# Mixture-of-experts stage of a decoder kernel: hidden activations made already turned, the expert weights as the held operand

## The chip, the cores and the metric

The kernel runs on one core of a Trainium2 chip. The metric is the device time of one launch in microseconds (us), as the median of several runs. Engines: PE is TensorE's matmuls, PEld its loads of weights (the operand that is held in the array), DVE is VectorE, ACT is ScalarE, POOL is GpSimd, SP is SyncE, from whose queue the transfers of this stage are issued.

## The reference, cut to what matters

Four decoder layers over x of shape (16, 128, 256), each with an attention, a cross attention and a feed-forward part. The last part, the feed-forward of layer 3, is a mixture of experts with a shared expert:

```python
E, K = (32, 4); F, FS = (176, 704); CAP = 32
probs = softmax(x @ Wr); topw, topi = top_k(probs, K)
...
xe = zeros((E, CAP, h)).at[sel, posc].add(x[tok] * valid)     # 32 tokens at most for each expert
g = silu(einsum('ech,ehf->ecf', xe, Wg))
u = einsum('ech,ehf->ecf', xe, Wu)
ye = einsum('ecf,efh->ech', g * u, Wd)
y_pair = ye[sel, posc] * (w * valid)
out = shared.at[tok].add(y_pair)
```

h is 256. All of it is in f32.

## The kernel before, in words

`build_program` runs thirteen stages one after another, with a barrier of all engines between them. The last, `L3_ffn`, has three parts, each with its own block of instruction streams and a barrier behind it: the router (L3r), which gathers the tokens of each expert by matmuls with a one-hot matrix into `xeT` (channels on the partitions, 32 experts x 32 places along the free axis); the experts (L3e), about which this document is; and the combining part with the shared expert (L3c), which loads its own weights when the experts' memory is free.

In L3e the 32 experts are taken in 8 groups of `PER` = 4. Four experts of `CAP` = 32 places fill 128 partitions. Per group:

- `hidden(g)`: for each half k of the 256 channels and each expert j a matmul whose held operand is xeT of that expert (128 channels x 32 places) and whose streamed operand is the gate's and the up-projection's weights side by side, 2 x 176 = 352 columns. `tile_position=(0, j * CAP)` puts the four experts into four column tiles of the array, and their results onto four quarters of the partitions of one PSUM bank: places on the partitions, F along the free axis.
- ScalarE takes silu of the first 176 columns (`act_g`), VectorE multiplies by the other 176 (`gu`, padded with zeros to 256 columns).
- `turn(g)`: two transposes on TensorE turn gu, so that F stands on the partitions; ScalarE copies them to `guT`.
- `down(g)`: with guT as the held operand (32 places) and the rows of Wd streamed (256 columns), again in four column tiles, over two chunks of F: 128 and F1 = 48 (`wd0`, `wd1`; the unused rows of wd1 are zero).
- VectorE copies the result to `ye`.

The order on TensorE is hidden(0), hidden(1), and then for each g: turn(g), hidden(g + 2), down(g). Banks, `act_g`, `gu` and `guT` are double. Semaphores: `made` (hidden done), `silu_ready`, `gu_ready`, `gu_turned`, `guT_ready`, `out_made` (down done), `out_ready` (bank copied).

The weights lie in SBUF in `SLOTS` = 7 slots. `load_group` issues four transfers a group from SP's queue; the first seven groups are issued during the router's part, and the eighth when down(0) has ended (`out_made`). At the start of L3e, `gu` is cleared by VectorE (`cleared`), for which TensorE waits.

A matmul in f32 shows as two records of load and two of matmul in the trace; a transpose as one of each. In L3c, line 3753 (a function also named hidden) is a matmul with weights held, 128 or 64 columns wide, and 128 tokens streamed. In the router, line 208 stands for `project` with `wr` (32 columns streamed) and `wse` (1 column), tokens held. Line 2350 belongs to layer 2's cross attention. Line 191 is `turn_tensor`.

Of the kernel before, what the change touches and what calls it, by code (L numbers as in the profile page):

```python
# [7 lines left out]
ALU = mybir.AluOpType  # L8
ACT = mybir.ActivationFunctionType
# [5 lines left out]
B, S, D = 16, 128, 256  # L15
C = D // 128
# [638 lines left out]
class Heads:  # L655
# [10 lines left out]
    SLOTS = 4  # L666
# [2775 lines left out]
def L3_ffn(kit, out):  # L3442
# [9 lines left out]
    with ExitStack() as ctx:  # L3452
# [10 lines left out]
        experts = ExitStack()  # L3463
        wx = Phase(kit, experts, "L3w")
        SLOTS = GROUPS - 1
        wgu = wx.sb("wgu", [128, SLOTS, PER, C, 2, F])
        wd0, wd1 = wx.sb("wd0", [128, SLOTS, PER, D]), wx.sb("wd1", [128, SLOTS, PER, D])
        group_loaded = [wx.sem(f"group_loaded{g}") for g in range(GROUPS)]
        wd1_cleared = wx.sem("wd1_cleared")

        def load_group(sp, g):
            e, i = slice(g * PER, (g + 1) * PER), g % SLOTS
            for n, name in enumerate(("L3_ffn_Wg", "L3_ffn_Wu")):
                sp.dma_start(wgu[:, i, :, :, n, :], dram[name][e].rearrange("e (k p) f -> p e k f", p=128)).then_inc(group_loaded[g], 16)
# [157 lines left out]

        with ExitStack() as inner:
            x = Phase(kit, inner, "L3e")
            act_g, gu = x.sb("act_g", [128, 2, F]), x.sb("gu", [128, 2, 2 * 128])
            guT = x.sb("guT", [128, 2, 2, 128])
            cleared, made, silu_ready, gu_ready, gu_turned, guT_ready, out_made, out_ready = (
                x.sem(n) for n in ("cleared", "made", "silu_ready", "gu_ready", "gu_turned", "guT_ready", "out_made", "out_ready"))
            hidden_bank, out_bank, turn_bank = (bank[0], bank[2]), (bank[1], bank[3]), (bank[4], bank[5])
            block = inner.enter_context(nc.Block())  # L3640

            @block.sync
            def _(sp):
                for g in range(SLOTS, GROUPS):
                    sp.wait_ge(out_made, g - SLOTS + 1)
                    load_group(sp, g)

            @block.tensor
            def _(pe):
                def hidden(g):  # L3650
                    pe.wait_ge(group_loaded[g], 64)
                    if g >= 2:
                        pe.wait_ge(gu_ready, g - 1)
                    for k in range(C):
                        for j in range(PER):
                            at = (g * PER + j) * CAP
                            last = pe.matmul(hidden_bank[g % 2][j * CAP:(j + 1) * CAP, 0:2 * F], xeT[:, k, at:at + CAP],
                                             wgu[:, g % SLOTS, j, k, :, :].rearrange("p n f -> p (n f)"),
                                             start=(k == 0), stop=(k == C - 1), tile_position=(0, j * CAP))
                    last.then_inc(made, 1)  # L3660

                def turn(g):
                    pe.wait_ge(gu_ready, g + 1)
                    if g >= 2:
                        pe.wait_ge(guT_ready, g - 1)
                    turn_tensor(kit, pe, turn_bank[g % 2], gu[:, g % 2, :], 2).then_inc(gu_turned, 1)

                def down(g):
                    pe.wait_ge(guT_ready, g + 1)
# [8 lines left out]
                pe.wait_ge(cleared, 1)  # L3678
                hidden(0)
                hidden(1)  # L3680
                for g in range(GROUPS):
                    turn(g)
                    if g + 2 < GROUPS:
                        hidden(g + 2)
                    down(g)

            @block.scalar
            def _(act):
                def silu(g):
                    act.wait_ge(made, g + 1)  # L3690
                    if g >= 2:
                        act.wait_ge(gu_ready, g - 1)
                    act.activation(act_g[:, g % 2, :], hidden_bank[g % 2][:, 0:F], ACT.Silu).then_inc(silu_ready, 1)

                silu(0)
                for g in range(GROUPS):
                    if g + 1 < GROUPS:
                        silu(g + 1)
                    act.wait_ge(gu_turned, g + 1)
                    if g >= 2:  # L3700
                        act.wait_ge(out_made, g - 1)
                    act.copy(guT[:, g % 2, :, :], turn_bank[g % 2][:, 0:256]).then_inc(guT_ready, 1)

            @block.vector
            def _(dve):
                def multiply(g):
                    dve.wait_ge(silu_ready, g + 1)
                    if g >= 2:
                        dve.wait_ge(gu_turned, g - 1)
                    dve.tensor_tensor(gu[:, g % 2, 0:F], act_g[:, g % 2, :], hidden_bank[g % 2][:, F:2 * F], ALU.mult).then_inc(gu_ready, 1)  # L3710

                dve.memset(gu[:, :, :], 0.0).then_inc(cleared, 1)
                dve.wait_ge(cleared, 1)
                multiply(0)
                for g in range(GROUPS):
                    if g + 1 < GROUPS:
                        multiply(g + 1)
                    dve.wait_ge(out_made, g + 1)
                    dve.tensor_copy(ye[:, g, :], out_bank[g % 2][:, 0:D]).then_inc(out_ready, 1)

        experts.close()

        with ExitStack() as inner:
# [273 lines left out]
```

## Time and profile before

| | us |
|---|---|
| median of 3 runs | 4000.31 (3997.57 to 4006.46) |
| the profiled execution, its own time | 4000.31 |
| its span, first to last instruction | 3998.5 |
| mean granted TensorE clock over the span | 0.912 |
| PE busy | 3305.6 (83%) |
| DVE busy | 2605.5 (65%) |
| ACT busy | 1760.2 (44%) |
| stage L3e, first weight load to the end of the last down | 3740.60 to 3764.81 |

A granted clock of 1.0 is 2.4 GHz and 0.5 is 1.2 GHz. The ends of matmuls are modelled, so that a busy PE says that it has work, not that its array streams at its peak. In rows of TensorE, "128*32 128x352" is: 128 rows and 32 columns of the array in use, and an operand of 128 partitions x 352 elements. The stage in question is 24 of 3998.5 us, so the head of the profile can't show it; its own stretch has to be read.

### The profile page before, as it was taken

How to read it: one execution, taken by the hardware profiler on the slowest of the kernel's cores; microseconds unless marked ns; L12 is line 12 of the kernel's file. 1: busy time of each engine (PE TensorE's matmuls, PEld its weight loads, DVE VectorE, ACT ScalarE, POOL GpSimd, SP SyncE). 2: the span in 40 equal slices, each digit the busy share in tenths (PEclk: the TensorE clock that was granted, in tenths of full speed). 3: DMA queues.
4: the chain of work that ended last, by engine and by line, in shares of the span. 5: the costliest groups of instructions: out<-in, count | busy, mean ns of one | idle time of the engine just before them, and what ended most of it. 6: DMA issues, size and time to landing. Idle time of an engine off the chain costs nothing. (4 is left out here: it accounts for less than half of the span.)

```text
span 3998.5 us, 78563 instructions
## 1 busy us (share of the span) xinstructions
PE 3305.6 (83%) x29008; PEld 2382.2 (60%) x29008; DVE 2605.5 (65%) x6900; ACT 1760.2 (44%) x3965; POOL 112.0 (3%) x129
## 2 busy tenths in 40 slices
PE   7899999444787988988898897487997789877899
PEld 6566665211565666656665665266886767654488
DVE  6555555688686777776767676776885168667433
ACT  2244344577345666666666665133333244331111
POOL 3000000000000000000000000000010000000000
PEclk9899999655898999999999999698777999898899
DMA  2000000000400000000000001100000000006100
GB/s 93 29 22 18 20 22 8 1 0 0 153 22 4 1 1 3 1 1 3 1 1 1 3 1 33 59 0 12 16 16 1 0 1 0 15 28 158 44 10 11
DMA packets 85652, 81.16 MB, mean 20 GB/s; under 512 B 12528, under 2 KB 78705, under 8 KB 84849
## 3 DMA queue, kind: packets, MB, share of 16 engines
q1 hardware_dynamic: 84288, 77.68, 6.4%
q8 instruction: 125, 2.05, 0.2%
q10 hardware_dynamic: 1200, 1.11, 0.1%
q14 instruction: 39, 0.31, 0.0%
HBM read 76.67 MB, written 2.11 MB: 20 GB/s over the span
## 5 line engine op out<-in xcount | busy, mean ns | idle before, releaser
L3085 PE MATMUL bank<-L1w_w,L1x_xqT 128*128 128x512 f32 x640 | 304.3, 599 | 2.1 <-DVE L1x_xqT L3340 2.1
L3148 PE MATMUL bank<-L1w_wp,L1x_catT 128*128 128x256 f32 x1024 | 244.0, 381 | 12.0 <-ACT L1x_catT L3256 12.0
L3346 DVE TENSOR_REDUCE L1x_ssq<-L1x_square 128x4 f32<-128x512 f32 x192 | 131.6, 685 | 148.0 <-ACT L1x_square L3218 143.7
L1046 DVE TENSOR_REDUCE L0x_top<-bank 128x4 f32<-128x512 f32 x256 | 159.1, 684 | 104.0 <-PE bank L972 100.9
L1031 ACT ACTIVATE L0x_P<-bank,L0x_level 128x512 f32<-128x512 f32 x256 | 155.1, 689 | 155.2 <-PE bank L992 155.2
L3250 ACT ACTIVATE L1x_cat<-bank,L1x_osum 128x128 f32<-128x128 f32 x512 | 146.4, 369 | 170.4 <-DVE L1x_osum L3377 170.4
L3148 PEld LDWEIGHTS bank<-L1w_wp,L1x_catT 128*128 128x128 f32 x1024 | 186.8, 190 | 49.2 <-ACT L1x_catT L3256 15.0
L3133 PE MATMUL bank<-L1x_v,L1x_PT 128*128 128x129 f32 x1024 | 147.2, 286 | 65.6 <-ACT L1x_PT L3245 65.6
L3107 PEld LDWEIGHTS bank<-ident,L1x_hat 128*128 128x128 f32 x768 | 91.2, 143 | 151.7 <-DVE L1x_hat L3356 115.3
L3228 ACT ACTIVATE L1x_hatT<-bank,L1w_affine 128x512 f32<-128x512 f32 x192 | 148.7, 775 | 70.6 <-PE bank L3107 68.5
L3218 ACT ACTIVATE L1x_square<-bank 128x512 f32<-128x512 f32 x192 | 115.6, 602 | 133.8 <-PE bank L3085 133.8
L3133 PEld LDWEIGHTS bank<-L1x_v,L1x_PT 128*128 128x128 f32 x1024 | 124.0, 191 | 81.1 <-ACT L1x_PT L3245 46.2
L3085 PEld LDWEIGHTS bank<-L1w_w,L1x_xqT 128*128 128x128 f32 x640 | 114.0, 192 | 97.6 <-issue 90.9
L3107 PE MATMUL bank<-ident,L1x_hat 128*128 128x128 f32 x768 | 118.5, 281 | 62.9 <-DVE L1x_hat L3356 62.9
L888 DVE TENSOR_TENSOR x_sb<-x_sb,bank 128x256 f32 (+1 forms) x112 | 47.0, 420 | 188.9 <-PE bank L208 186.4
L191 PE MATMUL bank<-ident,xn 128*128 128x128 f32 x320 | 72.4, 311 | 110.0 <-DVE xn L183 40.7
L3239 ACT ACTIVATE L1x_square<-bank,L1x_top 128x128 f32<-128x128 f32 x512 | 150.6, 407 | 0.0
L3115 PE MATMUL bank<-L1x_hatT 128*128 128x128 f32 x1024 | 142.4, 288 | 0.0
L957 PE MATMUL bank<-L0x_mask,ident 32*32 32x512 f32 x2048 | 134.3, 608 | 6.7 <-issue 6.7
L3356 DVE TENSOR_TENSOR L1x_hat<-bank,L1x_inv 128x512 f32<-128x512 f32 x192 | 132.8, 692 | 9.3
L3384 DVE TENSOR_TENSOR L1x_cat<-L1x_cat,L1w_smooth 128x512 f32<-128x512 f32 x128 | 88.7, 693 | 76.7 <-ACT L1x_cat L3250 76.7
L3115 PEld LDWEIGHTS bank<-L1x_hatT 128*128 128x128 f32 x1024 | 133.2, 205 | 0.0
(648 smaller groups left out, 7799.5 us busy)
## 6 DMA issues: line engine op xcount, KB each, us to landing
L0x_mask<-in_maskrows SPq DMA_DIRECT2D x16, 512.0 KB, 3.2
L3w_wgu<-in_L_ffn_Wg SPq DMA_DIRECT2D x8, 704.0 KB, 8.7
L3w_wgu<-in_L_ffn_Wu SPq DMA_DIRECT2D x8, 704.0 KB, 10.4
L1w_wp<-in_L_xattn_wproj SPq DMA_DIRECT2D x1, 4096.0 KB, 30.1
L3x_ctxT<-in_ctxT SPq DMA_DIRECT2D x32, 128.0 KB, 2.1
L3w_wd<-in_L_ffn_Wd SPq DMA_DIRECT2D x8, 512.0 KB, 9.3
L0x_ctxT<-in_ctxT SPq DMA_DIRECT2D x16, 128.0 KB, 2.8
L1w_w<-in_L_xattn_wq SPq DMA_DIRECT2D x1, 2048.0 KB, 9.2
```

Of the source, the lines that this page charges most:

```text
L957: pe.matmul(self.work_bank[r][32 * c:32 * c + 32, :], self.kit.ident[rows, rows], mask[rows, c, :].unsqueeze(1).to_broadcast([32, 4, 128]) ...
L1031: act.activation(self.P[:, i % 2, r, :], self.work_bank[r][:, :], ACT.Exp, bias=self.level[:, :]).then_inc(self.p_ready.sem, 1)
L1046: dve.tensor_reduce(self.top[:, s, 16 * c + 4 * r:16 * c + 4 * r + 4], self.work_bank[r][:, :].rearrange("p (h k) -> p h k", h=4), X, ALU.max,
L3085: last = pe.matmul(made_bank[n % 4][:, :], inputs(SOURCE[n], k), w[:, k, 4 * n:4 * n + 4, :], start=(k == 0), stop=(k == C - 1))
L3107: last = pe.transpose(flip_bank[n % 2][:, j * 128:(j + 1) * 128], hat[:, n % 2, j * 128:(j + 1) * 128], kit.ident[:, :])
L3115: last = pe.matmul(made_bank[m % 2][:, j * 128:(j + 1) * 128], hatT[:, q, :], hatT[:, k, :], start=True, stop=True)
L3133: last = pe.matmul(mix_bank[j // 2][:, (j % 2) * (d + 1):(j % 2 + 1) * (d + 1)], PT[:, m % 2, j * 128:(j + 1) * 128], v[:, g, :], start=Tr ...
L3148: last = pe.matmul(y_bank[:, 0:D], catT[:, j, :], wp[:, 4 * m + j, :], start=(m == 0 and j == 0), stop=(m == MG - 1 and j == 3))
L3228: act.activation(hatT[:, 4 * n:4 * n + 4, :], flip_bank[n % 2][:, :], ACT.Identity, scale=affine[:, 0, KIND[n]:KIND[n] + 1], bias=affine[: ...
L3239: last = act.activation(P[:, m % 2, j * 128:(j + 1) * 128], made_bank[m % 2][:, j * 128:(j + 1) * 128], ACT.Exp, bias=top[:, 4 * m + j:4 * ...
L3250: last = act.activation(cat[:, j * d:(j + 1) * d], mix_bank[j // 2][:, (j % 2) * (d + 1):(j % 2) * (d + 1) + d], ACT.Copy, scale=osum[:, j ...
L3356: dve.tensor_tensor(hat[:, n % 2, :].rearrange("p (h e) -> p h e", h=4), made_bank[n % 4][:, :].rearrange("p (h e) -> p h e", h=4), part.u ...
```

## The change

The gate's and the up-projection's weights get a tile each (`wg`, `wu`) in place of `wgu`, filled by the same transfers. In `hidden(g)` the operands trade places: for each of the two weights, each chunk of F (128 and 48 columns), each expert j and each half k, the weights are held and 32 places of xeT are streamed. The result has F on the partitions and stands in a 32-column strip of the bank: gate chunk 0, gate chunk 1, up chunk 0, up chunk 1, 128 columns each. silu and the product run in two instructions each, for the two chunks, and write `gu` directly in the form that down takes as held operand. `turn`, `guT`, its copy and two semaphores go. The order on TensorE becomes hidden(0), and for each g: hidden(g + 1), down(g). The copy of the result to `ye` moves from VectorE to ScalarE.

```diff
@@ L3_ffn: weights
-        wgu = wx.sb("wgu", [128, SLOTS, PER, C, 2, F])
+        wg, wu = (wx.sb(n, [128, SLOTS, PER, C, F]) for n in ("wg", "wu"))
...
-            for n, name in enumerate(("L3_ffn_Wg", "L3_ffn_Wu")):
-                sp.dma_start(wgu[:, i, :, :, n, :], dram[name][e].rearrange("e (k p) f -> p e k f", p=128)).then_inc(group_loaded[g], 16)
+            sp.dma_start(wg[:, i], dram["L3_ffn_Wg"][e].rearrange("e (k p) f -> p e k f", p=128)).then_inc(group_loaded[g], 16)
+            sp.dma_start(wu[:, i], dram["L3_ffn_Wu"][e].rearrange("e (k p) f -> p e k f", p=128)).then_inc(group_loaded[g], 16)
@@ L3e: tiles
-            act_g, gu = x.sb("act_g", [128, 2, F]), x.sb("gu", [128, 2, 2 * 128])
-            guT = x.sb("guT", [128, 2, 2, 128])
+            act_g, gu = x.sb("act_g", [128, 2, 2, 128]), x.sb("gu", [128, 2, 2, 128])
@@ L3e: TensorE
-                    for k in range(C):
-                        for j in range(PER):
-                            at = (g * PER + j) * CAP
-                            last = pe.matmul(hidden_bank[g % 2][j * CAP:(j + 1) * CAP, 0:2 * F], xeT[:, k, at:at + CAP],
-                                             wgu[:, g % SLOTS, j, k, :, :].rearrange("p n f -> p (n f)"),
-                                             start=(k == 0), stop=(k == C - 1), tile_position=(0, j * CAP))
+                    for s, w in enumerate((wg, wu)):
+                        for f, (f0, fn) in enumerate(((0, 128), (128, F1))):
+                            for j in range(PER):
+                                col = (2 * s + f) * 128 + j * CAP
+                                at = (g * PER + j) * CAP
+                                for k in range(C):
+                                    last = pe.matmul(hidden_bank[g % 2][0:fn, col:col + CAP], w[:, g % SLOTS, j, k, f0:f0 + fn],
+                                                     xeT[:, k, at:at + CAP], start=(k == 0), stop=(k == C - 1))
                     last.then_inc(made, 1)
 
-                def turn(g):
-                    pe.wait_ge(gu_ready, g + 1)
-                    if g >= 2:
-                        pe.wait_ge(guT_ready, g - 1)
-                    turn_tensor(kit, pe, turn_bank[g % 2], gu[:, g % 2, :], 2).then_inc(gu_turned, 1)
+                pe.wait_ge(cleared, 1)
+                hidden(0)
+                for g in range(GROUPS):
+                    if g + 1 < GROUPS:
+                        hidden(g + 1)
+                    pe.wait_ge(gu_ready, g + 1)
                     if g >= 2:
                         pe.wait_ge(out_ready, g - 1)
                     for f, wd in enumerate((wd0, wd1)):
                         for j in range(PER):
-                            last = pe.matmul(out_bank[g % 2][j * CAP:(j + 1) * CAP, 0:D], guT[:, g % 2, f, j * CAP:(j + 1) * CAP],
-                                             wd[:, g % SLOTS, j, :], start=(f == 0), stop=(f == 1), tile_position=(0, j * CAP))
+                            last = pe.matmul(out_bank[g % 2][j * CAP:(j + 1) * CAP, 0:D], gu[:, g % 2, f, j * CAP:(j + 1) * CAP], wd[:, g % SLOTS, j, :],
+                                             start=(f == 0), stop=(f == 1), tile_position=(0, j * CAP))
                     last.then_inc(out_made, 1)
...
@@ L3e: ScalarE
-                    act.activation(act_g[:, g % 2, :], hidden_bank[g % 2][:, 0:F], ACT.Silu).then_inc(silu_ready, 1)
+                    act.activation(act_g[:, g % 2, 0, :], hidden_bank[g % 2][:, 0:128], ACT.Silu)
+                    act.activation(act_g[0:F1, g % 2, 1, :], hidden_bank[g % 2][0:F1, 128:256], ACT.Silu).then_inc(silu_ready, 1)
...
-                    act.wait_ge(gu_turned, g + 1)
-                    if g >= 2:
-                        act.wait_ge(out_made, g - 1)
-                    act.copy(guT[:, g % 2, :, :], turn_bank[g % 2][:, 0:256]).then_inc(guT_ready, 1)
+                    act.wait_ge(out_made, g + 1)
+                    act.copy(ye[:, g, :], out_bank[g % 2][:, 0:D]).then_inc(out_ready, 1)
@@ L3e: VectorE
-                    dve.tensor_tensor(gu[:, g % 2, 0:F], act_g[:, g % 2, :], hidden_bank[g % 2][:, F:2 * F], ALU.mult).then_inc(gu_ready, 1)
+                    dve.tensor_tensor(gu[:, g % 2, 0, :], act_g[:, g % 2, 0, :], hidden_bank[g % 2][:, 256:384], ALU.mult)
+                    dve.tensor_tensor(gu[0:F1, g % 2, 1, :], act_g[0:F1, g % 2, 1, :], hidden_bank[g % 2][0:F1, 384:512],
+                                      ALU.mult).then_inc(gu_ready, 1)
```

## Rows read from the trace of the kernel before

**Rows 1.** The page's head: the span, then each engine's busy time.
```profile
span 3998.5 us, 78563 instructions
...
PE 3305.6 (83%) x29008; PEld 2382.2 (60%) x29008; DVE 2605.5 (65%) x6900; ACT 1760.2 (44%) x3965; POOL 112.0 (3%) x129
```

**Rows 2.** Windows of the expert stage (its first line names the columns).
```profile
core 0: us, PE busy (x) PEld busy (x) DVE busy (x) ACT busy (x) POOL busy (x), PEclk, DMA share, GB/s
...
3738.90:3745.70 6.80, 5.10 (x33) 1.63 (x34) 0.82 (x2) 1.71 (x3) 0.00 (x0) 0.50 0.01 4
...
3745.70:3766.20 20.50, 18.19 (x240) 7.92 (x239) 5.20 (x15) 5.10 (x15) 0.00 (x0) 1.00 0.39 107
```

**Rows 3.** Waits, 3740 to 3766: who <- whom: total us, times, longest.
```profile
DVE L3f_ye L3719 <- PE bank L3674: 14.2, 8, 2.0
...
PEld bank L3657 <- DMA L3w_wd<-in_L_ffn_Wd: 0.2, 1, 0.2
```

**Rows 4.** Timeline of the stage: start us, us, engine, line, op, form, count, idle before.
```profile
3740.60 4.92 PE L3657 MATMUL bank<-L3w_wgu,L3f_xeT 128*32 128x352 f32 x32 [5.30 <-DVE L3e_gu L3712]
...
3745.45 0.29 PEld L191 LDWEIGHTS bank<-ident,L3e_gu 128*128 128x128 f32 x2 [1.13 <-issue]
...
3748.12 0.20 PEld L191 LDWEIGHTS bank<-ident,L3e_gu 128*128 128x128 f32 x2 [0.41 <-issue]
...
3748.81 0.13 PEld L3657 LDWEIGHTS bank<-L3w_wgu,L3f_xeT 128*32 128x32 f32 x4 [0.17 <-issue]
...
3749.11 0.13 PEld L3657 LDWEIGHTS bank<-L3w_wgu,L3f_xeT 128*32 128x32 f32 x4 [0.17 <-issue]
...
3750.67 0.20 PEld L191 LDWEIGHTS bank<-ident,L3e_gu 128*128 128x128 f32 x2 [0.41 <-issue]
...
3761.84 1.07 PE L3674 MATMUL bank<-L3w_wd,L3e_guT 128*32 128x256 f32 x16 [0.46 <-ACT L3e_guT L3702]
...
3762.84 0.20 PEld L191 LDWEIGHTS bank<-ident,L3e_gu 128*128 128x128 f32 x2 [0.41 <-issue]
...
3763.74 1.07 PE L3674 MATMUL bank<-L3w_wd,L3e_guT 128*32 128x256 f32 x16 [0.46 <-ACT L3e_guT L3702]
```

**Rows 5.** The chain that ended last, 3730 to 3790: start us, us, what.
```profile
3767.85 6.96 DMA L3c_wsd<-in_L_ffn_Wsd
```

**Rows 6.** Timeline, two stretches of the router stage (half clock, then full).
```profile
3629.54 0.97 PEld L208 LDWEIGHTS bank<-L3r_wr,xnT 128*128 128x128 f32 x4
...
3697.97 0.53 PEld L208 LDWEIGHTS bank<-L3r_wr,xnT 128*128 128x128 f32 x4
```

**Rows 7.** Tile L3r_wse: duration ns min/median/max, first and last start us, forms.
```profile
L208 PEld LDWEIGHTS bank<-L3r_wse,xnT x64: 192/192/333, 3618.1 to 3720.4; 128*128 128x128 f32 x64
```

**Rows 8.** Line 3657 (same columns).
```profile
L3657 PEld LDWEIGHTS bank<-L3w_wgu,L3f_xeT x128: 106/110/177, 3740.6 to 3759.4; 128*32 128x32 f32 x128
...
L3657 PE MATMUL bank<-L3w_wgu,L3f_xeT x128: 459/459/795, 3740.6 to 3759.7; 128*32 128x352 f32 x128
```

**Rows 9.** Groups by form: busy us, mean ns, idle before us.
```profile
L3753 PEld LDWEIGHTS bank<-xnT,L3c_wsg 128*64 128x64 f32 x64 | 6.6, 136 | 1.9
```

**Rows 10.** Windows elsewhere (columns as in rows 2).
```profile
2776.30:2779.80 3.50, 3.01 (x28) 2.92 (x28) 3.40 (x7) 2.14 (x4) 1.90 (x1) 0.99 0.02 5
...
2779.80:2786.60 6.80, 6.06 (x28) 4.99 (x28) 6.15 (x21) 2.42 (x5) 0.00 (x0) 0.50 0.13 39
...
3622.80:3636.50 13.70, 12.42 (x32) 7.23 (x32) 10.93 (x44) 1.07 (x5) 0.00 (x0) 0.50 1.16 291
```

**Rows 11.** Timeline from 2776.3 (columns as in rows 4).
```profile
2776.25 1.87 PEld L2350 LDWEIGHTS bank<-L2x_v,L2x_Cm 128*128 128x128 f32 x16
```

**Rows 12.** Groups by line of the expert stage, 3740 to 3766 (columns as in rows 9).
```profile
L3702 ACT COPY L3e_guT<-bank 128x256 f32<-128x256 f32 x8 | 3.0, 373 | 7.0 <-PE bank L191 6.8
...
L3710 DVE TENSOR_TENSOR L3e_gu<-L3e_act_g,bank 128x176 f32<-128x176 f32 x8 | 2.6, 330 | 5.1 <-ACT L3e_act_g L3693 5.1
...
L3693 ACT ACTIVATE L3e_act_g<-bank 128x176 f32<-128x176 f32 x8 | 2.5, 318 | 10.0 <-PE bank L3657 10.0
```

**Rows 13.** Tile L3w_wgu: its transfers (columns as in rows 7), and their time to landing.
```profile
L3474 SPq DMA_DIRECT2D L3w_wgu<-in_L_ffn_Wu x8: 577/2244/3209, 3616.3 to 3748.7; - x8
...
DMA to landing us min/median/max: 4.6/9.0/11.2
```

More of the change, by code:

```diff
@@ L3634, in L3_ffn @@
             x = Phase(kit, inner, "L3e")
-            act_g, gu = x.sb("act_g", [128, 2, F]), x.sb("gu", [128, 2, 2 * 128])
-            guT = x.sb("guT", [128, 2, 2, 128])
-            cleared, made, silu_ready, gu_ready, gu_turned, guT_ready, out_made, out_ready = (
-                x.sem(n) for n in ("cleared", "made", "silu_ready", "gu_ready", "gu_turned", "guT_ready", "out_made", "out_ready"))
-            hidden_bank, out_bank, turn_bank = (bank[0], bank[2]), (bank[1], bank[3]), (bank[4], bank[5])
+            act_g, gu = x.sb("act_g", [128, 2, 2, 128]), x.sb("gu", [128, 2, 2, 128])
+            cleared, made, silu_ready, gu_ready, out_made, out_ready = (
+                x.sem(n) for n in ("cleared", "made", "silu_ready", "gu_ready", "out_made", "out_ready"))
+            hidden_bank, out_bank = (bank[0], bank[2]), (bank[1], bank[3])
             block = inner.enter_context(nc.Block())
@@ L3653, in hidden @@
                         pe.wait_ge(gu_ready, g - 1)
-                    for k in range(C):
-                        for j in range(PER):
-                            at = (g * PER + j) * CAP
-                            last = pe.matmul(hidden_bank[g % 2][j * CAP:(j + 1) * CAP, 0:2 * F], xeT[:, k, at:at + CAP],
-                                             wgu[:, g % SLOTS, j, k, :, :].rearrange("p n f -> p (n f)"),
-                                             start=(k == 0), stop=(k == C - 1), tile_position=(0, j * CAP))
-                    last.then_inc(made, 1)
-                def turn(g):
-                    pe.wait_ge(gu_ready, g + 1)
-                    if g >= 2:
-                        pe.wait_ge(guT_ready, g - 1)
-                    turn_tensor(kit, pe, turn_bank[g % 2], gu[:, g % 2, :], 2).then_inc(gu_turned, 1)
-                def down(g):
-                    pe.wait_ge(guT_ready, g + 1)
+                    for s, w in enumerate((wg, wu)):
[6 more added lines that the diff above has]
+                                                     xeT[:, k, at:at + CAP], start=(k == 0), stop=(k == C - 1))
+                    last.then_inc(made, 1)
+                pe.wait_ge(cleared, 1)
[3 more added lines that the diff above has]
+                        hidden(g + 1)
+                    pe.wait_ge(gu_ready, g + 1)
                     if g >= 2:
@@ L3673, in down @@
                         for j in range(PER):
-                            last = pe.matmul(out_bank[g % 2][j * CAP:(j + 1) * CAP, 0:D], guT[:, g % 2, f, j * CAP:(j + 1) * CAP],
-                                             wd[:, g % SLOTS, j, :], start=(f == 0), stop=(f == 1), tile_position=(0, j * CAP))
+                            last = pe.matmul(out_bank[g % 2][j * CAP:(j + 1) * CAP, 0:D], gu[:, g % 2, f, j * CAP:(j + 1) * CAP], wd[:, g % SLOTS, j, :],
+                                             start=(f == 0), stop=(f == 1), tile_position=(0, j * CAP))
                     last.then_inc(out_made, 1)
[L3678 to L3685, printed above, removed]
             @block.scalar
@@ L3698, in _ @@
                         silu(g + 1)
-                    act.wait_ge(gu_turned, g + 1)
-                    if g >= 2:
-                        act.wait_ge(out_made, g - 1)
-                    act.copy(guT[:, g % 2, :, :], turn_bank[g % 2][:, 0:256]).then_inc(guT_ready, 1)
+                    act.wait_ge(out_made, g + 1)
+                    act.copy(ye[:, g, :], out_bank[g % 2][:, 0:D]).then_inc(out_ready, 1)
             @block.vector
             def _(dve):
-                def multiply(g):
+                dve.memset(gu[:, :, :, :], 0.0).then_inc(cleared, 1)
+                dve.wait_ge(cleared, 1)
+                for g in range(GROUPS):
                     dve.wait_ge(silu_ready, g + 1)
                     if g >= 2:
-                        dve.wait_ge(gu_turned, g - 1)
-                    dve.tensor_tensor(gu[:, g % 2, 0:F], act_g[:, g % 2, :], hidden_bank[g % 2][:, F:2 * F], ALU.mult).then_inc(gu_ready, 1)
[L3712 to L3719, printed above, removed]
+                        dve.wait_ge(out_made, g - 1)
+                    dve.tensor_tensor(gu[:, g % 2, 0, :], act_g[:, g % 2, 0, :], hidden_bank[g % 2][:, 256:384], ALU.mult)
+                    dve.tensor_tensor(gu[0:F1, g % 2, 1, :], act_g[0:F1, g % 2, 1, :], hidden_bank[g % 2][0:F1, 384:512],
+                                      ALU.mult).then_inc(gu_ready, 1)
         experts.close()
```

## Prediction, made before the changed kernel was run

> **What bounds the kernel now.** I read the page's head and its clock line first [rows 1]: one core, TensorE busy 83% of the span, no other engine near that. But the diff touches one stage of 24 us near the end, so what counts is what ends last there. The window table [rows 2] gives the stage: TensorE is busy 18.2 of the 20.5 us from 3745.7 on, VectorE 5.2 and ScalarE 5.1, and the granted clock is 0.5 until 3745.7 and 1.0 after it. The table of who waits for whom [rows 3] says the same from the other side: VectorE waits 14.2 us for `bank` (TensorE's result of down), and TensorE's largest wait for a transfer is 0.2 us. In the timeline [rows 4] one group of four experts repeats every 2.55 us at the full clock: two transposes, hidden of group g+2, down of group g. The stage runs from the first load at 3740.60 to the end of the last down at 3764.81: 24.2 us. After it nothing on TensorE overlaps: stage L3c issues its own loads when the expert stage has ended and waits about 7 us for them [rows 5]. So a microsecond more here is a microsecond more in the kernel.
>
> **How the work on TensorE changes.** One f32 matmul of the code is two records. Now hidden(g) is 16 records, each with 32 columns of weights held (tokens) and 352 streamed, four column tiles side by side; four of them take 0.295 us at the full clock (loads at 3748.81 and 3749.11; 0.295 before rounding, as 352 columns are half the 0.59 of half clock) [rows 4] and 0.59 at half ((4.92 - 0.79)/7). After the change hidden(g) is 2 weights x 2 chunks of F x 4 experts x 2 halves of D = 32 matmuls = 64 records: 32 that hold 128 columns, 32 that hold 48, all streaming only 32 columns, with no tiles side by side. They are loads of weights with a sliver of matmul each. The two transposes a group, the guT copy and their waits go away. Down stays as it is.
>
> **The price of a record.** The nearest rows are the router's `wr` matmuls, 128 columns held and 32 streamed: four loads in 0.53 us at the full clock and in 0.97 at half [rows 6], one lasting 0.192 or 0.333 [rows 7], so (0.53 - 0.192)/3 = 0.112 us each and (0.97 - 0.333)/3 = 0.213. The `wse` ones, which stream 1 column, have the same pace, so it is the load that sets it. For 48 columns there is no row; it lies between 32 and 64 columns, whose loads last 0.110 and 0.136 us against 0.192 for 128 at full clock, 0.177 (32) against 0.333 (128) at half [rows 7 to 9]: 0.85 and 1.63 ns a column. So 0.112 - 80 x 0.00085 = 0.044 us, and 0.213 - 80 x 0.00163 = 0.083 at half. Bounds: the streaming of 32 columns alone (0.59 x 32/352 = 0.053 at half) and the 128-column price (0.213).
>
> **Switches.** When the held shape changes, TensorE empties first. In [rows 4] the load of the transposes starts at 3762.84, 0.07 us before the modelled end of the down matmuls before it (3762.91); at half clock it is 3745.45 against 3745.52, 0.07 too. A modelled matmul of 352 columns lasts 0.459 at full and 0.795 at half [rows 8], which is its streaming plus 0.166 or 0.208. With 32 columns a switch costs 0.027 + 0.166 - 0.07 = 0.12 us at full, 0.053 + 0.208 - 0.07 = 0.19 at half, behind the last load. hidden(g) has four blocks of 16 records (128, 48, 128, 48 wide) and so four switches; bounds are nothing and twice that. Down's own switch is in its 1.00 us (3761.84 to 3762.84); at half, four passes of 256 columns at 0.427 and 0.20 for first load and emptying are 1.91.
>
> **The clock decides the sum.** The stage is entered at half clock, after 5.3 us in which TensorE waited for VectorE [rows 2, 4]. Now it rises at 3745.7, after 352-column streams back to back. What does it do under loads with little streaming? The stretch from 2776.3 shows it [rows 10, 11]: it is mostly records of line 2350, 128 columns held and 17 streamed, every 0.112 us ((1.87 - 0.192)/15), loads busy 2.92 and matmuls "busy" 3.01 of 3.5 us, no long gap; at its end the granted clock goes from 1.0 to 0.5 and stays there for the next 6.8 us with TensorE busy 6.06. At 3622.8 to 3636.5, half clock, 12.42 of 13.7 us busy with gaps between streams, it doesn't rise either [rows 10]. A busy row of TensorE is thus no sign of the full level; little streaming is followed by 1.2 GHz. After the change, at half clock, a 128-wide block streams 32 columns in 0.053 of each 0.213 us; only down, 1.7 of some 12 us, streams densely. I take half clock all through.
> The Trainium skill ("TensorE: Matmul & The Clock Gate", LDWEIGHTS) gives a load as its columns divided by 1.2 ns, with no term for the clock. The rows at full clock agree (0.112), those at half (0.213) don't. By that rule the 1.2 GHz sum would be 2 x (16 x 0.107 + 16 x 0.053 + 0.38) + 1.91 = 7.8 us a group and the kernel 4038 us, an estimate from that page.
>
> **The sum.** Per group at half clock: 2 x (16 x 0.213 + 16 x 0.083 + 2 x 0.19) + 1.91 = 2 x (3.41 + 1.33 + 0.38) + 1.91 = 12.15 us. Eight groups less the last emptying: 97.1 us where 24.2 stand now, +72.9.
>
> **What I cost at nothing.** ScalarE has two silus and the copy of ye, at most 2 x 0.318 + 0.373; VectorE two products, at most 2 x 0.330 [rows 12]; both lie beside 12 us of TensorE. PE queues hidden(g+1) ahead of down(g), so gu of g is ready long before; behind each wait on `gu_ready` stands only work of TensorE that needs it. At the end silu(7) and multiply(7) (at most 1.3 us and some 0.2 for handing over) lie beside down(6), 1.91 us; were down at full clock, 0.5 us would show once. ScalarE waiting on `out_made` holds up only silu(g+2), whose input comes later. Group 7's loads wait on SP for down(0), which now ends near 3763 instead of 3748; they land at most 11.2 us after issue [rows 13], and hidden(7) starts near 3824, so 50 us of cover remain. The transfers read the same rows of F and put them in other places. The first seven groups are issued from 3616 on [rows 13], well ahead. The memset of gu has 512 elements as before. L3c starts at half clock as now and may find the full level up to a few us earlier or later: +-2 us, in the range.
> The profiled execution took 4000.31 us, which is also the median of the three, and its span is 3998.5: 4000.3 + 72.9 = 4073.2 us.
>
> **Rivals.**
> A. The full clock after all. Continuous work lifts it as it does now, 5.1 us after the start. For it: the present stage does just that, and no gap of note remains. Against: the stretch at 2776.3 [rows 10]. A group is 2 x (16 x 0.112 + 16 x 0.044 + 2 x 0.12) + 1.00 = 6.5 us, eight are 51.8, 2.5 more for the start at half: +30, 4030 us. That is also what the Trainium skill leads to (same page, "What's actually happening" and "Why this matters for your kernels": sustained activity releases the throttle, idle gaps bring it back); the stretch at 2776.3 in this trace contradicts it. Chance 0.12.
> B. The clock goes up for part of the time, after down passes. About midway, 4052 us. Chance 0.05; the range takes it in.
> C. The 48-wide records cost what the 128-wide do (0.213), as if the load were always of the whole array: +0.130 x 32 x 8 = +33, 4106 us. Against: the durations by width [rows 7 to 9]. Chance 0.04. If they cost what a 64-wide one would, 0.109, it is 4080, inside my case.
> D. The other side: successive loads run beside one another, as the column tiles' do (four loads in 0.13 us, each lasting 0.110, so 0.007 apart, [rows 4, 8]). Then hidden has 64 records at about 0.007 us, a group 0.45 + 0.49 + 1.00 = 1.94 us instead of 2.55, the chain of transposes is gone, and the kernel is 5 us faster: 3995. It decides below (2.55 - 1.00 - 0.49)/64 = 0.017 us a record. Against: whole-array loads follow at 0.112 in every row. Chance 0.01.
> E. No change that can be told, because something else sets the stage's end. Nothing waits for a transfer in it but 0.2 us [rows 3]. Chance 0.01.
> F. Loads keep 0.112 us at half clock too, and only the streaming slows. 2 x (16 x 0.112 + 16 x 0.053 + 0.38) + 1.91 = 7.95 us a group, +39, 4040 us. Against: 0.213 [rows 6]. Chance 0.01.
> My forecast has 0.76.
>
> **Numbers.** 4073 us. Unknown prices move it by -8 (48-wide at the streaming bound) or -6 (no switch cost), +7 (64-wide price) or +6 (double switches), +-2 for the next stage's clock: 4059 to 4088. I widen the lower end to 4050 for B; A, C and F stay out: 4050 to 4090. A measurement of this kernel tells about 0.2% (8 us) from no change. Faster 0.01, same 0.01, slower 0.98.
>
> **What would show it.** In the profile after: granted clock 0.5 from the stage's start to its end; 512 records in hidden that stream 32 columns, loads of 128 columns lasting 0.333 us and spaced 0.213, those of 48 lasting about 0.20 and spaced 0.083; a group every 12.2 us; gaps of some 0.2 us at each change of width; ScalarE and VectorE idle for TensorE; no wait for group 7's loads; all before 3740 us unchanged. Wrong it is if the clock reaches 1.0 in the stage (loads of 0.192), or if the 48-wide records are paced like the 128-wide.

## The result, and the profile after

The changed kernel takes 4073.03 us (median of 4, 4070.45 to 4079.12) against 4003.1 before (median of 4): ratio 1.018, 95% interval 1.0167 to 1.0195. The forecast was 4073. The profiled execution has a span of 4068.7 us, 70.2 more than before, and the expert stage alone, from its first weight load to the modelled end of its last down, went from 24.2 us to 94.3 (3739.62 to 3833.89): 70.1 us more. Ahead of it the changed kernel's trace is 1.0 us shorter, behind it 1.1 us longer.

The windows of the stage in the changed kernel, the granted clock (PEclk) being the third number from the end:

```profile
core 0: us, PE busy (x) PEld busy (x) DVE busy (x) ACT busy (x) POOL busy (x), PEclk, DMA share, GB/s
3739.60:3759.50 19.90, 19.88 (x128) 19.38 (x128) 0.47 (x2) 1.02 (x3) 0.00 (x0) 0.50 0.01 2
3759.50:3761.40 1.90, 1.90 (x19) 0.61 (x17) 0.48 (x2) 0.43 (x2) 0.00 (x0) 0.50 0.00 0
3761.40:3833.60 72.20, 72.20 (x500) 62.50 (x496) 2.86 (x12) 5.20 (x19) 0.00 (x0) 0.50 0.11 31
3833.60:3837.00 3.40, 0.29 (x6) 0.00 (x0) 0.41 (x1) 0.37 (x1) 0.00 (x0) 1.00 0.14 26
3837.00:3850.70 13.70, 5.58 (x24) 4.96 (x25) 2.77 (x3) 0.37 (x1) 0.00 (x0) 0.50 0.42 153
```

Where [rows 2] had 0.50 for 5 us and 1.00 for the rest, the clock here is 0.50 for all of the stage but its last 0.3 us, with TensorE "busy" 72.20 of 72.20 us. It rises at 3833.6, in the second of the two down passes that end the stage one behind the other, and then there is nothing left to do. L3c starts at 0.50, as before.

The groups by line and form in the stage (busy us, mean ns, idle before):

```profile
L3659 PEld LDWEIGHTS bank<-L3f_xeT,L3w_wu 128*128 128x128 f32 x128 | 27.9, 330 | 0.5
...
L3673 PE MATMUL bank<-L3w_wd,L3e_gu 128*32 128x256 f32 x128 | 15.1, 630 | 0.0
...
L3659 PE MATMUL bank<-L3f_xeT,L3w_wu 128*48 128x32 f32 x128 | 11.9, 269 | 0.0
...
L3659 PEld LDWEIGHTS bank<-L3f_xeT,L3w_wu 128*48 128x48 f32 x128 | 10.8, 192 | 0.5
...
L3683 ACT ACTIVATE L3e_act_g<-bank 128x128 f32<-128x128 f32 x8 | 2.2, 278 | 76.3 <-PE bank L3659 76.3
L3702 DVE TENSOR_TENSOR L3e_gu<-L3e_act_g,bank 48x128 f32<-48x128 f32 x8 | 2.2, 272 | 0.0
```

A load of 128 columns lasts 330 ns on average, one of 48 columns 192. ScalarE and VectorE need less than 0.3 us an instruction. Down's matmuls last 630 ns where those of 352 columns had a median of 459 in [rows 8]. The timeline of one group, then the same stretch cut at the end of the first 128-wide block:

```profile
3749.57 4.91 PEld L3659 LDWEIGHTS bank<-L3f_xeT,L3w_wg 128*128 128x128 f32 x32
...
3754.54 4.91 PEld L3659 LDWEIGHTS bank<-L3f_xeT,L3w_wu 128*128 128x128 f32 x32
...
3759.52 1.94 PE L3673 MATMUL bank<-L3w_wd,L3e_gu 128*32 128x256 f32 x16
...
3761.38 4.91 PEld L3659 LDWEIGHTS bank<-L3f_xeT,L3w_wg 128*128 128x128 f32 x32 [0.81 <-issue]
...
3761.51 0.37 SPq L3473 DMA_DIRECT2D L3w_wg<-in_L_ffn_Wg  x1
```

```profile
3749.57 3.49 PEld L3659 LDWEIGHTS bank<-L3f_xeT,L3w_wg 128*128 128x128 f32 x16
```

32 records of one weight (128-wide block, 48-wide block) take 4.97 us, down with the emptying behind it 1.86, the group 11.81 (3749.57 to 3761.38) where [rows 4] had 2.55. Inside the 128-wide block a record takes (3.49 - 0.33)/15 = 0.211 us on average, the first two being closer together than the rest. The load of the eighth group is issued at 3761.51, behind down(0).

Waits (total, times, longest) and the transfer in the chain that leads into L3c:

```profile
DVE L3e_gu L3701 <- ACT L3e_act_g L3684: 88.1, 8, 11.3
ACT L3e_act_g L3683 <- PE bank L3659: 76.3, 8, 9.5
...
PEld bank L3659 <- issue: 4.9, 6, 0.8
```

```profile
3836.79 7.82 DMA L3c_wsd<-in_L_ffn_Wsd
```

Both other engines wait for TensorE: ScalarE 76.3 us for it directly, VectorE 88.1 for ScalarE and so for it in turn. TensorE waits for no transfer in the stage; what idles its loads is "issue", 4.9 us in all, which is the emptying behind six down passes, 0.8 us each. The transfer of 7.82 us has its counterpart in [rows 5], 6.96: L3c waits for its loads as before.

### The profile page after: what moved, and what is told of

It is laid out like the page before. It is cut to its first block and busy times, and to the rows that moved or that the text cites. A ratio compares the mean times of both kernels' runs of the same rounds, so it can differ in the third digit from the quotient of the medians.

```text
span 4068.7 us, 79292 instructions
## 1 busy us (share of the span) xinstructions
PE 3377.5 (83%) x29375; PEld 2455.3 (60%) x29376; DVE 2602.7 (64%) x6900; ACT 1760.7 (43%) x3973; POOL 111.9 (3%) x129
## 6 DMA issues: line engine op xcount, KB each, us to landing
L3w_wu<-in_L_ffn_Wu SPq DMA_DIRECT2D x8, 704.0 KB, 10.3
```

## The experiments

Ten further kernels ran. "Stage" is the span of the expert stage in the profile, "group" the time from one group to the next; the median of the kernel before on the same chip stands beside each time. A kernel with a single timed run has no interval; of those the stage in the trace is read, and the time only roughly.

| kernel | us | before, same chip | ratio, interval | stage us | group us |
|---|---|---|---|---|---|
| changed kernel | 4073.0 | 4003.1 | 1.018 (1.0167 to 1.0195) | 94.3 | 11.81 |
| wide0 | 4030.9 | 3998.1 | 1.0083 (1.0066 to 1.01) | 55.6 | 6.63 |
| tri | 4043.0 | 3998.1 | 1.0114 (1.0097 to 1.0131) | 63.1 | 7.38 |
| no48 | 4047.5 | 3998.1 | one run | 70.3 | 8.83 |
| blocks2 | 4067.5 | 3998.1 | one run | 84.9 | 11.53, two of 8.42 and 8.49 |
| after_warm | 4062.7 | 3998.6 | one run | 91.4 | 11.81, one of 9.03 |
| after_dense | 4071.8 | 4002.8 | one run | 87.6 from hidden(0) | 11.81, one of 9.05 |
| tri_best | 4033.2 | 3998.6 | one run | 57.9 | 6.24 at full clock |
| noturn | 3998.5 | 3998.6 | one run | 22.3 | 2.04 |
| before_warm | 3997.2 | 3998.6 | 0.9995 (0.9986 to 1.0004) | 21.8 | 2.55 |
| early_c | 3992.0 | 4002.8 | 0.9978 (0.9967 to 0.9989) | 21.7 | 2.55 |

**wide0: four times the columns in the same records.** Edit to the changed kernel:

```diff
-                                col = (2 * s + f) * 128 + j * CAP
-                                at = (g * PER + j) * CAP
+                                wide = 128 if f == 0 else CAP
+                                first = 0 if f == 0 else j * CAP
+                                col, at = (2 * s + f) * 128 + first, g * 128 + first
...
-    hidden_bank[g % 2][0:fn, col:col + CAP] ... xeT[:, k, at:at + CAP]
+    hidden_bank[g % 2][0:fn, col:col + wide] ... xeT[:, k, at:at + wide]
```

> The changed kernel, but each matmul of the 128-wide blocks streams all 128 places of the group instead of the 32 of its own expert (same 512 records in hidden, same loads; three quarters of what it adds is overwritten, and the result of three experts with it, so the output isn't the reference's). Theory 1 (the expert stage is slow because, with so little streamed, TensorE stays at 1.2 GHz; a 128-wide record is paced by its load, and 128 streamed columns take no longer than that load): the clock rises within the first group, a record takes 0.112 us instead of 0.213, a group about 6.7 us instead of 11.8, the stage about 56 us instead of 94.3, the kernel about 4035 us. Theory 2 (the clock has to do with something else, as with the idle time ahead of the stage, or doesn't matter; records cost what they cost): no faster, and if the streaming comes on top of the load, up to 0.16 x 32 x 8 = 41 us slower.

Windows, and groups by form from 3746 on:

```profile
3740.30:3745.50 5.20, 5.15 (x33) 4.86 (x33) 0.00 (x0) 0.61 (x1) 0.00 (x0) 0.50 0.01 3
3745.50:3796.00 50.50, 50.39 (x609) 43.16 (x608) 3.82 (x16) 6.07 (x24) 0.00 (x0) 1.00 0.16 44
```

```profile
L3660 PE MATMUL bank<-L3f_xeT,L3w_wu 128*128 128x128 f32 x126 | 16.1, 281 | 0.0
L3660 PEld LDWEIGHTS bank<-L3f_xeT,L3w_wu 128*128 128x128 f32 x125 | 14.6, 191 | 0.3
...
L3660 PEld LDWEIGHTS bank<-L3f_xeT,L3w_wu 128*48 128x48 f32 x128 | 6.4, 124 | 1.0
```

TensorE is given more to do and the stage is 38.7 us shorter than the changed kernel's. The clock is up from 3745.5, 128-wide loads last 191 ns instead of 330 and 48-wide ones 124 instead of 192, though their own matmuls are unchanged. A group takes 6.63 us. So the clock is the larger part of the loss. The four times longer streaming is nearly free: at full clock the loads of a 128-wide block follow at 0.112 us with 32 columns streamed (after_dense) and with 128 (here), and only the step from the block's last load to the next block's first is longer, 0.313 us instead of 0.233.

**tri: the same with the right output.** Edit to the changed kernel:

```diff
-                                at = (g * PER + j) * CAP
+                                at, wide = (g * PER + j) * CAP, 128 - j * CAP
...
-    hidden_bank[g % 2][0:fn, col:col + CAP] ... xeT[:, k, at:at + CAP]
+    hidden_bank[g % 2][0:fn, col:col + wide] ... xeT[:, k, at:at + wide]
```

> The changed kernel, but each matmul of hidden streams the places from its own expert to the last of the group: 128, 96, 64 and 32 columns for experts 0 to 3. The later experts overwrite their own strips, so the output stays the reference's. 2.5 times the streamed columns, the same loads. Theory 1: the clock doesn't rise in the first block, but does within the first two or three groups, after a down pass with a 128-wide block behind it; then a group takes 7.3 us, the stage 60 to 75 us instead of 94.3, the kernel near 4046 us. Theory 2: at half clock a group takes 13.9 us, the stage 111 us, the kernel near 4090 us.

```profile
3744.70:3753.20 8.50, 8.44 (x44) 8.28 (x44) 0.01 (x1) 0.63 (x1) 0.00 (x0) 0.50 0.01 2
3753.20:3808.00 54.80, 54.64 (x598) 48.61 (x597) 3.82 (x16) 6.11 (x24) 0.00 (x0) 1.00 0.15 41
```

The stage is 63.1 us, 31.2 less; the kernel stands 44.9 us over the one before on its chip, where the changed kernel stood 69.9 over. The clock rises after 8.5 us, in the first group and before any down, sooner than expected.

**no48: without the 48-wide blocks.** Edit to the changed kernel:

```diff
-                        for f, (f0, fn) in enumerate(((0, 128), (128, F1))):
+                        for f, (f0, fn) in enumerate(((0, 128),)):
```

> The changed kernel without the 48-wide blocks (the rows 128 to 175 of the hidden layer, their silu and product are left out). By the trace after, such a block is 16 x 0.080 + 0.18 = 1.46 us: a group 11.8 - 2 x 1.46 = 8.9 us, the stage 71 us instead of 94.3. If a 48-wide record's cost lay in a floor that its neighbours share, less would go. The clock stays at 0.5 by theory 1, unless down, now 1.9 of 8.9 us, is enough to lift it; then the stage is shorter still, 45 us or so.

```profile
3740.50:3810.60 70.10, 70.05 (x384) 60.11 (x384) 2.31 (x8) 5.44 (x16) 0.00 (x0) 0.50 0.12 32
```

The stage is 70.3 us, 24.0 less, 0.50 throughout: 16 blocks at 1.50 us, against 1.46 expected. So the narrow blocks cost what their own records and switches add up to, and no floor shared with their neighbours shows.

**blocks2: another order of the same 512 records.** Edit to the changed kernel:

```diff
-                    for s, w in enumerate((wg, wu)):
-                        for f, (f0, fn) in enumerate(((0, 128), (128, F1))):
+                    for f, (f0, fn) in enumerate(((0, 128), (128, F1))):
+                        for s, w in enumerate((wg, wu)):
```

> The changed kernel with the loops over weights and chunks exchanged, so that both 128-wide blocks come first and then both 48-wide ones: three changes of width a group instead of five, output as before. A change of width costs 0.18 us at half clock by the trace: 2 x 0.18 x 8 = 2.9 us less in the stage (91.4 instead of 94.3). If what looks like a cost of the switch is only the end of the last matmul and would be paid anyway, nothing changes.

TensorE's timeline and windows around the first of two rises:

```profile
3774.26 1.49 PE L3659 MATMUL bank<-L3f_xeT,L3w_wg 128*48 128x32 f32 x16
3775.57 1.47 PE L3659 MATMUL bank<-L3f_xeT,L3w_wu 128*48 128x32 f32 x16
3776.96 1.80 PE L3673 MATMUL bank<-L3w_wd,L3e_gu 128*32 128x256 f32 x16
3778.69 1.97 PE L3659 MATMUL bank<-L3f_xeT,L3w_wg 128*128 128x32 f32 x16
3780.50 2.33 PE L3659 MATMUL bank<-L3f_xeT,L3w_wu 128*128 128x32 f32 x16
```

```profile
3775.10:3778.50 3.40, 3.40 (x41) 2.40 (x39) 0.48 (x2) 0.43 (x2) 0.00 (x0) 0.50 0.25 57
3778.50:3781.90 3.40, 3.40 (x33) 3.21 (x29) 0.00 (x0) 0.37 (x1) 0.00 (x0) 1.00 0.02 5
3781.90:3785.40 3.50, 3.50 (x37) 3.42 (x36) 0.00 (x0) 0.00 (x0) 0.00 (x0) 0.50 0.00 0
```

Most groups take 11.53 us, 0.28 less, for two changes of width: 0.14 us each, not 0.18. The stage however is 84.9 us and not 91.4, as the expectation had left something out: the clock rises three times (3778.5, 3799.0 and, inside the last down passes, 3829.7), each time in or behind a down pass that has the two 48-wide blocks ahead of it. The first two times it falls again in the middle of a gapless run of records (3781.9 and 3802.4), 3.2 and 3.5 us after the 128-wide records began. The work is the same, only its order changed; whether the order raised the clock is not shown, since this is one trace, and the next two kernels, which keep the changed kernel's order, each have a rise behind a down pass in the middle of the stage too.

**after_warm and after_dense: enter the stage at full clock.** The same work, in two places. after_warm (and, to the kernel before, before_warm) adds behind the router's last matmul:

```diff
                 last.then_inc(filled, 1)
+                for n in range(4):
+                    pe.matmul(bank[3][:, :], zero[:, 0:128], zero[:, :], start=True, stop=True)
```

and after_dense adds in the stage:

```diff
                 pe.wait_ge(cleared, 1)
+                for n in range(12):
+                    pe.matmul(bank[4][:, :], xeT[:, 0, 0:128], xeT[:, 0, 0:512], start=True, stop=True)
                 hidden(0)
```

> The changed kernel with the same four added matmuls, so that it enters the stage at full clock. Theory 1 (sparse streaming lets the clock fall): it falls to 0.5 within the first group and stays there; the stage takes some 90 us instead of 94.3. Theory 3 (the level at entry is what is kept, as the records follow one another without a gap): the clock stays at 1.0, a record takes 0.112 us, a group 6.5 us, the stage 52 us, the kernel near 4028 us.

> The changed kernel with twelve matmuls of 128x512 on xeT into an unused bank, in the expert stage itself, right ahead of hidden(0) with no gap between (10.2 us of work at full clock; output unchanged). They are to bring the clock to 1.0 before the first sparse record, which the added matmuls ahead of the barrier did for 0.3 us only. Theory 1 (sparse streaming lets the clock fall): hidden(0) starts at 0.112 us a record, the clock falls to 0.5 within the first group without any gap on TensorE, and groups take 11.8 us as before: the stage, from hidden(0) on, about 90 us. Theory 3 (the level at entry is kept while records follow without a gap): a group 6.5 us, the stage from hidden(0) on 52 us.

after_warm doesn't tell the theories apart at the entry: the added work ends 1.9 us ahead of the stage, and 0.3 us into it the clock is at 0.5. Later in it stands one more rise and fall between two gapless stretches (0.50 up to 3804.7, 1.00 up to 3808.1):

```profile
3736.40:3804.70 68.30, 68.30 (x464) 60.59 (x463) 2.86 (x12) 4.36 (x17) 0.00 (x0) 0.50 0.12 33
3804.70:3808.10 3.40, 3.40 (x41) 3.21 (x38) 0.00 (x0) 0.37 (x1) 0.00 (x0) 1.00 0.02 5
```

after_dense does tell them apart:

```profile
3737.91 12.39 PE L3665 MATMUL bank<-L3f_xeT 128*128 128x512 f32 x24 [5.29 <-DVE L3e_gu L3697]
3750.13 2.70 PE L3659 MATMUL bank<-L3f_xeT,L3w_wg 128*128 128x32 f32 x32
3752.77 2.95 PE L3659 MATMUL bank<-L3f_xeT,L3w_wu 128*128 128x32 f32 x32
3755.64 4.56 PE L3659 MATMUL bank<-L3f_xeT,L3w_wg 128*128 128x32 f32 x26
```

```profile
3741.60:3749.70 8.10, 8.10 (x20) 3.56 (x19) 0.00 (x0) 0.00 (x0) 0.00 (x0) 1.00 0.00 0
3749.70:3755.30 5.60, 5.60 (x64) 5.23 (x62) 0.00 (x0) 0.00 (x0) 0.00 (x0) 1.00 0.00 0
3755.30:3779.20 23.90, 23.90 (x167) 20.85 (x164) 1.43 (x6) 1.66 (x7) 0.00 (x0) 0.50 0.34 92
3779.20:3782.60 3.40, 3.40 (x42) 3.27 (x38) 0.00 (x0) 0.37 (x1) 0.00 (x0) 1.00 0.00 0
```

From 3749.7 on the sparse records follow the dense ones directly and at full clock: 32 records in 2.70 us of timeline instead of 5.05. 5.6 us later, with no gap on TensorE, the clock falls, and the groups take 11.81 us again. Theory 3, that the level at entry is what is kept, has fallen. Later, as in after_warm, there is one more rise (3779.2) behind a down pass, and a fall 3.4 us on:

```profile
3779.24 2.81 PE L3659 MATMUL bank<-L3f_xeT,L3w_wg 128*128 128x32 f32 x32
3781.98 4.54 PE L3659 MATMUL bank<-L3f_xeT,L3w_wu 128*128 128x32 f32 x32
```

These are the changed kernel's own records at full clock: 32 of them take 3781.98 - 3779.24 = 2.74 us from start to start, where they take 4.97 at half. The added work, 12.2 us, is more than the 6.7 us by which it shortens the rest of the stage; the one time, 4071.8 us, can't be told from the changed kernel's.

**noturn: what the change saves.** Edit to the kernel before:

```diff
-                    turn(g)
                     if g + 2 < GROUPS:
                         hidden(g + 2)
                     down(g)
...
-    guT[:, g % 2, f, j * CAP:(j + 1) * CAP]
+    gu[:, g % 2, f * 128 + j * CAP:f * 128 + (j + 1) * CAP]
```

> The kernel before with turn, guT and its copy left out: down takes gu as it is, so the output isn't the reference's. It prices the side on which the change saves. By the timeline before, a transpose pass with its two switches is 0.44 us of each 2.55 us group: 3.5 us less in all, and up to 1 us more at the end, where the chain product, transposes, copy, down lies bare: the stage takes 20 to 21 us instead of 24.2. If turn covers a wait that is there anyway, nothing changes.

The waits of TensorE for transfers, and its timeline at the place:

```profile
PE bank L3657 <- DMA L3w_wd<-in_L_ffn_Wd: 2.1, 1, 2.1
```

```profile
3756.59 2.22 PE L3657 MATMUL bank<-L3w_wgu,L3f_xeT 128*32 128x352 f32 x16 [2.13 <-DMA L3w_wd<-in_L_ffn_Wd]
```

A group takes 2.04 us instead of 2.55, which is 0.51 less and more than the 0.44 expected, but the stage is 22.3 us, not 20 to 21. hidden(7) now waits 2.1 us for the eighth group's loads, which are issued behind down(0) and take as long as before: it starts 10.3 us after the first of them is issued, in the kernel before 10.5. The clock falls for 3.4 us on top (0.50 from 3757.0 to 3760.4). So the transposes had a use: they covered the tail of that transfer, which shows in [rows 3] as only 0.2 us. The saving side of the change is 2 us here, and about 4 by my estimate (with the wait of 2.1 added) if the loads were earlier.

**before_warm.** The edit is above.

> The kernel before, with four more matmuls of 128x512 on zeros into an unused bank, put on TensorE behind the router's last one, in the 5.3 us in which it waits for VectorE to copy xeT out (3.4 us of work at full clock, output unchanged). Theory 1 (what TensorE streamed just before sets the clock of the stage's start): the expert stage starts at 1.0 instead of 0.5, hidden(0) and hidden(1) take 2.4 us instead of 4.9, the stage 21.8 us instead of 24.2; the kernel 2 to 2.5 us faster, at the edge of what can be measured. Otherwise the stage stays at 24.2, or starts later if the added work holds up the barrier.

```profile
3733.93 3.60 PE L3551 MATMUL bank<-L3r_zero 128*128 128x512 f32 x8
3739.38 2.57 PE L3659 MATMUL bank<-L3w_wgu,L3f_xeT 128*32 128x352 f32 x32 [1.85 <-DVE L3e_gu L3714]
```

In the trace it is as expected: hidden(0) and hidden(1) take 2.57 us of timeline together, where [rows 4] has 4.92, and the stage takes 21.8 us. In the time of the kernel it can't be told from no change (0.9986 to 1.0004).

**tri_best.** Edits to the changed kernel: those of after_warm and blocks2, and that of tri for the 128-wide blocks (f == 0) alone.

> The changed kernel with all that helped or may help and leaves the output as it is: 128 to 32 columns streamed in the 128-wide blocks alone, both 128-wide blocks ahead of both 48-wide ones, and the four added matmuls ahead of the stage. At full clock all through: 32 x 0.112 + 32 x 0.044 + three switches = 5.3 us, down 1.0, a group 6.3 us, the stage 51 us. It then shows what the swap of operands costs without the clock: 27 us over the stage before. If the 48-wide blocks and down side by side let the clock fall, a group at 0.5 takes 11.5 us.

```profile
3741.60:3758.70 17.10, 17.10 (x127) 16.36 (x130) 0.95 (x4) 0.86 (x4) 0.00 (x0) 0.50 0.00 1
3758.70:3797.80 39.10, 39.03 (x504) 33.89 (x496) 2.87 (x12) 5.19 (x19) 0.00 (x0) 1.00 0.21 57
```

A group at full clock is 6.24 us (6.3 expected), but the stage 57.9 and not 51: the clock fell 1.7 us after the entry and came back only at 3758.7, in the first down pass. Of the forms of the swap that keep the output it is the fastest, and still 33.7 us slower than the stage before.

**early_c: the wait behind the stage.** Edit to the kernel before: that of before_warm, and the shared expert's weights wsg and wsu get memory of their own, so that they can be loaded during the expert stage:

```diff
+                sp.dma_start(wsg[:, :, :], chunked(dram["L3_ffn_Wsg"])).then_inc(shared_loaded, 16)
+                sp.dma_start(wsu[:, :, :], chunked(dram["L3_ffn_Wsu"])).then_inc(shared_loaded, 16)
                 for g in range(SLOTS, GROUPS):
                     sp.wait_ge(out_made, g - SLOTS + 1)
                     load_group(sp, g)
...
-                pe.wait_ge(loaded, 64)
+                pe.wait_ge(shared_loaded, 32)
...
+                        pe.wait_ge(loaded, 32)
                         for f in range(FULL):
```

> The kernel before with the four added matmuls ahead of the expert stage, and with the loads of wsg and wsu issued at the start of the expert stage instead of at the start of the combining one (wsd stays there, and only the first matmul that reads it waits for it; output unchanged). If the 9.5 us in which TensorE is idle between the stages are the wait for these two loads, most of it goes: xn is there 2 us after the barrier, so 7 us less, plus 2.4 for the clock at the stage's start and up to 2 for that of the combining stage, whose first matmuls run at 0.5: about 3988 us. If the eighth group's loads are held up behind them on the queue and hidden(7) waits, some 2 to 3 us of it come back.

TensorE's timeline where the two stages meet:

```profile
3763.29 1.07 PE L3683 MATMUL bank<-L3w_wd,L3e_guT 128*32 128x256 f32 x16 [0.46 <-ACT L3e_guT L3711]
3766.68 0.41 PE L191 MATMUL bank<-ident,xn 128*128 128x128 f32 x2 [2.32 <-DVE xn L183]
3767.55 4.66 PE L3759 MATMUL bank<-xnT,L3l_wsg 128*128 128x128 f32 x24 [0.46 <-ACT xnT L3818]
```

The combining stage's transposes start at 3766.68, 3.4 us after the start of the last down pass, where before it was 11.1 us (3763.74 to 3774.85, with 10.04 us idle). No wait for the eighth group appears. The kernel takes 3992.0 us against 4002.8: 0.2% less than the kernel before, with the interval clear of 1. That is 10.8 us, where the terms of the expectation add up to 11.4 at most; its own figure, 3988, fits a kernel before of about 4000. In the trace 7.7 us of it lie in this gap and 2.5 in the stage (21.7 instead of 24.2). It is the one version here that is faster than the kernel before by more than its interval, and it owes nothing to the change.

## Why the prediction was right, point by point

**What bounds.** Right: 70.1 of 70.2 us arose in the stage, and nearly all of it is TensorE's own work.

**Price of a 128-wide record.** Right: 0.213 us in the steady part of a block, as forecast from the router's rows.

**Price of a 48-wide record.** 0.083 forecast between two widths, 0.080 measured (the loads of a block 0.080 us apart in the trace, no48 the same by its total). Rival C (0.213) is out.

**Switches.** 0.19 forecast at half clock; the step from the last load of a block to the next block's is 0.397 us behind a 128-wide record and 0.259 behind a 48-wide one, thus 0.184 and 0.179 over the pace. blocks2 shows that only 0.14 of it is saved when a switch goes, since the first loads behind a switch come closer together (0.165 instead of 0.213).

**Down.** 1.91 forecast, 1.86 measured. Except for the 128-wide record the terms erred a little upward: 12.15 us a group forecast, 11.81 measured, and 97.1 us against 94.3 in the stage. The hit to the microsecond in the median is partly luck: the sum was 2.8 us too large in the stage, and the median of the kernel before (4000.3 then, 4003.1 with a fourth run) made up for it. In the range, the lower figure of 4059 leaves out the 2 us for the next stage that the upper one, 4088, takes in; it changes nothing, as the stated range was wider.

**The clock.** The step that decided, and right: 0.50 from the first to the last hidden record. wide0 shows it from one side (more streaming, same loads: full clock) and after_dense from the other (full clock at entry, lost again without a gap). Rival A would have had 4030 us. It goes with the rule of the Trainium skill, "TensorE: Matmul & The Clock Gate", "What's actually happening" and "Why this matters for your kernels": activity releases the throttle, and idle gaps bring it back. This case's traces differ: in after_dense TensorE had no gap at all and lost the clock; in the changed kernel it was busy 72.20 of 72.20 us and had it only for the last 0.3 us of the stage.

**Rival B.** That the changed kernel had no rise in the middle of the stage is in part luck. after_warm and after_dense, with its records in its order, have one each behind a down pass, and one is worth 11.81 - 9.05 = 2.8 us. The forecast of half clock all through had put such rises aside, with a chance of 0.05; the range would have taken in one or two.

**Rival F and the rule on loads.** Rival F, loads at 0.112 us at half clock too, is out: they are 0.213 apart for 128 columns and 0.080 for 48. The Trainium skill's rule ("TensorE: Matmul & The Clock Gate", LDWEIGHTS) is a load's columns divided by 1.2, in ns. At the full clock the spacing here is near it (112 ns where it gives 107 for 128 columns), at half it is not: 213 and 80 ns are the columns divided by 0.6.

**What the swap costs by itself.** No run held the full clock all through, so this is an estimate. The changed kernel's group at full clock is 2 x 2.74 (after_dense) + 1.00 for down = 6.48 us, near the 6.5 of rival A, and eight are 51.8. The stage before takes 21.8 at full clock (before_warm). So 30.0 us of the 70.1 come from holding the wide weights for 32 streamed columns each. The other 40.1 come from the clock: 94.3 - 51.8 = 42.5, less the 2.4 that the kernel before pays too, at its start.

**Costs taken as nothing.** Silus, products and copy: no matmul waits for them, as forecast, and TensorE's loads only once, 0.2 us for a product at the stage's end. L3c starts at half clock as before and reaches 1.0 at 3850.7; from the stage's end to the end of the span it is 234.8 us against 233.7, inside the +-2 that I allowed. I said that the eighth group's loads would have 50 us of cover; they had. noturn shows that in the kernel before they had almost none, which my reading of the 0.2 us as no wait at all had passed over; the forecast doesn't rest on it.

**Left open.** How much streaming keeps the full clock isn't settled by these runs. In tri the clock rose before the first down pass; I have no account of that moment beyond that tri streams more. In blocks2 it rose in mid-stage twice, in after_warm and after_dense once, in the changed kernel not at all; with one trace of each, order and mere timing can't be told apart.

## What to carry to other kernels

Which operand is held decides what a small matmul costs: hold the narrow one and stream the wide one, in column tiles if it is narrow enough, even at the price of a transpose (0.5 us a group here, against 3.9 for the swap at full clock). A TensorE that is busy in every row can still run at half its clock if it mostly loads weights: read the granted clock in the windows of the stage, and look for a stretch of the same kernel with the same ratio of loading and streaming before costing anything at the full level. When a stage is short and steady, its neighbours' waits may be worth more than its inside: of the idle 10 us ahead of L3c, 7.7 went in early_c, where what the change saves, the transposes, is worth 2 us.

## What the runs showed of the hardware that was not expected

Streaming three more experts' columns for nothing (wide0) made the stage 41% shorter, 55.6 us instead of 94.3. The clock can fall while TensorE has no gap: in after_dense at 3755.3, behind 5.6 us of sparse records, and in blocks2 at 3781.9. In the middle of the stage one rise is worth 2.8 us (after_dense), and two and a third at the end are most of what blocks2 gains: 9.4 us, of which 8 x 0.28 = 2.2 are the order's by count. A rise of the clock can be of no use: in the changed kernel it came at 3833.6, 0.3 us before the stage's last matmul was done.
